# Fewer warm-up products between the filter layers, and three of four steps of the Y network on GpSimd

**Profiler page.** The page is one execution under the profiler, slowest core; times in us unless marked ns, Lnnn a source line. Parts: engine busy times, 40 slices in busy tenths (PEclk is TensorE's granted clock), DMA queues, the critical chain, the costliest instruction groups (busy, mean ns, idle before and its releaser), DMA issues.

```text
span 588.2 us, 11695 instructions
## 1 busy us (share of the span) xinstructions
PE 580.2 (99%) x3781; PEld 520.0 (88%) x3782; DVE 475.1 (81%) x736; ACT 272.7 (46%) x521; POOL 0.2 (0%) x4
## 2 busy tenths in 40 slices
PE   8899999999999999999999999999999999999997
PEld 2799999999999999999999999999999999999996
DVE  5488888888888888888888888888888888888885
ACT  2345455455455454454454454454454454454441
POOL 0000000000000000000000000000000000000000
PEclk9899999999999999999999999999999999999999
DMA  7899999999999999999999999999999999999943
GB/s 251 236 400 412 413 413 416 403 377 404 382 391 387 378 381 398 396 381 390 378 386 394 397 381 389 383 385 391 391 391 392 384 389 390 374 397 378 403 167 143
DMA packets 73399, 218.98 MB, mean 372 GB/s; under 512 B 7408, under 2 KB 24176, under 8 KB 73392
## 3 DMA queue, kind: packets, MB, share of 16 engines
q1 hardware_dynamic: 72560, 218.10, 97.0%
q10 hardware_dynamic: 832, 0.79, 0.7%
HBM read 151.56 MB, written 67.31 MB: 372 GB/s over the span
## 4 chain that ended last, share of the span: by engine, by line
PE 97%; DMA 1%; DVE 1%; issue 0%; ACT 0%
PE psz L245 19%; PE psy L291 15%; PE psy L293 15%; PE psy L292 15%; PE psz L244 10%; PE psz L243 10%; PE psz L242 10%; PE psy L220 1%; DMA t_stage<-filters_reversed 1%; PE psz L235 1%; DMA nets<-networks 0%; DMA filters_reversed<-grow 0%; DVE turns L396 0%; DVE y_out L454 0%; DVE rest L402 0%
## 5 line engine op out<-in xcount | busy, mean ns | idle before, releaser
L344 ACT CAST z_hi<-psz 128x512 fp32r<-128x512 f32 x256 | 150.2, 587 | 292.3 <-PE psz L245 292.3
L437 DVE TENSOR_TENSOR z_lo<-psz,z_hi 128x512 fp32r<-128x512 f32 x256 | 176.5, 690 | 84.4 <-ACT z_hi L344 84.4
L454 DVE SCALAR_TENSOR_TENSOR y_out<-x_side,bias_bc,psy 128x512 f32<-128x512 f32 x256 | 190.1, 743 | 14.6 <-PE psy L293 0.5
L245 PE MATMUL psz<-t_raw,x_raw 128*128 128x128 f32 x1022 | 197.0, 274 | 0.0
L242 PE MATMUL psz<-t_hi,x_hi 128*128 128x256 f32 x511 | 175.7, 344 | 0.0
L291 PE MATMUL psy<-z_hi,t_hi 128*128 128x512 f32 x384 | 162.3, 423 | 0.0
L245 PEld LDWEIGHTS psz<-t_raw,x_raw 128*128 128x128 f32 x1022 | 159.3, 192 | 0.0
L293 PE MATMUL psy<-z_lo,t_hi 128*128 128x512 f32 x384 | 150.6, 392 | 0.0
L292 PE MATMUL psy<-z_hi,t_lo 128*128 128x512 f32 x384 | 149.9, 390 | 0.0
L244 PE MATMUL psz<-t_hi,x_lo 128*128 128x256 f32 x511 | 145.1, 284 | 0.0
L243 PE MATMUL psz<-t_lo,x_hi 128*128 128x256 f32 x511 | 144.3, 282 | 0.0
(11 more groups left out here) (34 smaller groups left out, 38.9 us busy)
## 6 DMA issues: line engine op xcount, KB each, us to landing
x_raw<-x_dram SPq DMA_DIRECT2D x128, 512.0 KB, 8.0
x_side<-x_turned_dram SPq DMA_DIRECT2D x128, 512.0 KB, 8.8
out_dram<-y_out SPq DMA_DIRECT2D x128, 512.0 KB, 7.2
t_stage<-filters_reversed SPq DMA_DIRECT2D x61, 256.0 KB, 8.5
t_stage<-filters_reversed ACTq DMA_DIRECT2D x2, 256.0 KB, 6.6
nets<-networks SPq DMA_DIRECT2D x2, 194.0 KB, 2.6
t_stage<-filters_reversed ACTq DMA_DIRECT2D x2, 128.0 KB, 3.6
filters_reversed<-grow SPq DMA_DIRECT2D x2, 96.0 KB, 2.2
```

The source lines that it names most:

```text
L245: return pe.matmul(ps[:, 0:H], raw, t_raw[:, c, f, :], start=False, stop=True)
L344: nc.scalar.copy(z_hi[:, s, :, a, :], psz[:, s, a, :, :]).then_inc(z_hi_done, 1)
L437: nc.vector.tensor_tensor(z_lo[:, s, :, a, :], psz[:, s, a, :, :], z_hi[:, s, :, a, :].bitcast(F32), ALU.subtract).then_inc(z_lo_done, 1)
L454: nc.vector.scalar_tensor_tensor(out=y_out[:, q, a, :, :], in0=x_side[:, side_slot(q), a, :, :], scalar=scale, in1=psy[:, s, a, :, :], op0 ...
```

**Old kernel.**

| what | value |
|---|---|
| median of 3 runs | 587.72 us (586.92 to 587.94) |
| the profiled execution: its own time, its span | 590.02 us, 588.2 us |
| TensorE busy | 580.2 us (99%) |
| VectorE, ScalarE, GpSimd busy | 475.1, 272.7, 0.2 us |
| first network product; last one (Y, fourth) | starts at 3.30 us; at 13.82 us |
| first product of the main part | starts at 20.13 us |
| one layer's `turns`, `whole`, `rest`, `reduced` on VectorE | 0.41, 0.23, 0.29, 0.23 us |
| sine on ScalarE | 0.31 us |

**Reference program.**

```python
def _implicit_filter(z, w1, b1, w2, b2, w3, b3, wo, freq, t, deltas):
    h = jnp.sin(freq * (z @ w1 + b1))
    h = jnp.sin(freq * (h @ w2 + b2))
    h = jnp.sin(freq * (h @ w3 + b3))
    h = h @ wo
    decay = jnp.exp(-t * jnp.abs(deltas))
    return h * decay
...
hx = _implicit_filter(z, Xw1, ..., Xfreq, t, deltas)
hy = _implicit_filter(z, Yw1, ..., Yfreq, t, deltas)
k = jnp.einsum('ijk,imk->ijmk', hx, hy)[0]
k = jnp.transpose(k, (2, 0, 1))
k_f = jnp.fft.rfft2(k, s=(512, 512)) / 512
u_f = jnp.fft.rfft2(x, s=(512, 512))                 # x: (4, 64, 256, 256)
y = jnp.fft.irfft2(u_f * k_f, s=(512, 512))[..., :256, :256]
out = y + x * bias[:, None, None]
```

**Patch.**

`WARM_START` goes from 4 to 5, `WARM_LAYER` from (2, 3, 3) to (1, 1, 1) and `WARM_END` from 18 to 20. The operands of the warm-up products are a constant column of ones, spread by stride 0, in place of a zeroed tile; the memset of that tile and the wait for it are gone. For the Y network `whole`, `rest` and `reduced` are done by GpSimd; `turns` of both networks, and all four steps of X, stay on VectorE.

```diff
-WARM_START = 4
-WARM_LAYER = (2, 3, 3)
-WARM_END = 18
+WARM_START = 5
+WARM_LAYER = (1, 1, 1)
+WARM_END = 20
...
-        idle = sb("idle", [P, 2 * S], mybir.dt.bfloat16)
+        idle = nc.const_aps.tensor_like(1.0, nets[:, 0, 0:1], mybir.dt.bfloat16)
...
-                    pe.matmul(psy[:, 0, 0, :, :], idle[:, 0:P], idle[:, :], start=True, stop=True)
-
-            pe.wait_ge(idle_ready, 1)
+                    pe.matmul(psy[:, 0, 0, :, :], idle.broadcast_to([P, P]), idle.broadcast_to([P, 2 * S]), start=True, stop=True)
+
             warm_up(WARM_START)
...
+        @block.gpsimd
+        def _(pool):
+            for l in range(LAYERS):
+                pool.wait_ge(mlp_step[1], STEPS * l + 1)
+                nc.gpsimd.tensor_scalar(whole[:, 1, :], turns[:, 1, :], ROUND, ROUND,
+                                        ALU.add, ALU.subtract).then_inc(mlp_step[1], 1)
+                pool.wait_ge(mlp_step[1], STEPS * l + 2)
+                nc.gpsimd.tensor_tensor(rest[:, 1, :], turns[:, 1, :], whole[:, 1, :],
+                                        ALU.subtract).then_inc(mlp_step[1], 1)
+                pool.wait_ge(mlp_step[1], STEPS * l + 3)
+                nc.gpsimd.tensor_scalar(reduced[:, 1, :], rest[:, 1, :], 0.5, -0.5,
+                                        ALU.min, ALU.max).then_inc(mlp_reduced[1], 1)
+
         @block.vector
         def _(dve):
-            nc.vector.memset(idle[:, :], 0.0).then_inc(idle_ready, 1)
...
             for l in range(LAYERS):
-                for f in range(2):
...
+                if l == 0:
+                    dve.wait_ge(rate_ready, 2)
+                dve.wait_ge(mlp_product[1], l + 1)
+                nc.vector.tensor_scalar(turns[:, 1, :], layer_product(l, 1), cols[1][:, l:l + 1],
+                                        rate[:, 1:2], ALU.add, ALU.mult).then_inc(mlp_step[1], 1)
```

More of the change, by code:

```diff
@@ L99, in build_program @@
         psy = ctx.enter_context(nc.psum_tensor("psy", [P, 2, 2, 2, S], F32))
-        idle_ready = sem("idle_ready")
         nets_landed = [sem(f"nets_landed{f}") for f in range(2)]
@@ L391, in _ @@
             for l in range(LAYERS):
-                for f in range(2):
[L393 to L406, removed]
+                if l == 0:
+                    dve.wait_ge(rate_ready, 1)
@@ new lines, in _ @@
+                dve.wait_ge(mlp_product[0], l + 1)
+                nc.vector.tensor_scalar(turns[:, 0, :], layer_product(l, 0), cols[0][:, l:l + 1],
+                                        rate[:, 0:1], ALU.add, ALU.mult).then_inc(mlp_step[0], 1)
+                dve.wait_ge(mlp_step[0], STEPS * l + 1)
+                nc.vector.tensor_scalar(whole[:, 0, :], turns[:, 0, :], ROUND, ROUND,
+                                        ALU.add, ALU.subtract).then_inc(mlp_step[0], 1)
+                dve.wait_ge(mlp_step[0], STEPS * l + 2)
@@ new lines, in _ @@
+                nc.vector.tensor_tensor(rest[:, 0, :], turns[:, 0, :], whole[:, 0, :],
+                                        ALU.subtract).then_inc(mlp_step[0], 1)
+                dve.wait_ge(mlp_step[0], STEPS * l + 3)
+                nc.vector.tensor_scalar(reduced[:, 0, :], rest[:, 0, :], 0.5, -0.5,
+                                        ALU.min, ALU.max).then_inc(mlp_reduced[0], 1)
+                if l == 0:
+                    dve.wait_ge(rate_ready, 2)
+                dve.wait_ge(mlp_product[1], l + 1)
```

**Estimate beforehand.** TensorE bounds the main part, by its start and clock. Start 0.1 to 0.4 us earlier plus 1.8 us of clock sum to 1.9 to 2.2 us, less if the clock comes up late: 585.8 us, range 584.6 to 588.0.

**Outcome.**

| | before | after |
|---|---|---|
| median | 588.05 us (586.92 to 589.96, 22 runs) | 588.94 us (588.55 to 589.89, 22 runs) |
| the profiled execution: time, span | 590.02 us, 588.2 us | 589.81 us, 588.0 us |
| last Y product starts | 13.82 us | 14.10 us |
| closing warm-up products | 18, from 14.18 to 18.24 us | 20, from 14.72 to 21.77 us |
| X rows ready (`t_hi` written) | 19.98 us | 19.97 us |

A forecast was written before the change was run, and what follows sets the result against it.

The forecast's parts named there:

- the clock term of 1.8 us: Behind the main part's start, 20.6 to 24.2 us: 3.6 us of work takes half as long at full clock, 1.8 us.
- the end of the closing products: Prologue: twenty products from near 13.8 us last 6.3 us, to about 20; main part 0.1 to 0.4 us earlier.
- the Y layer's round trip: Y network: GpSimd at 0.4 us a step and lower-clock products make it some 2.85 us, from 2.19.
- this way to slower: GpSimd steps of about 1 us stretch Y layers to 4.6 us; TensorE held until 24.5; 590.3 us; slower's chance 0.14.
- The step on the X rows: Prologue: `grow` of X about 1.1 us earlier, store and load (2.33 and 3.43 us) move along, ready near 19.0.

**Why the prediction was wrong.**

The forecast was 585.8 us, 2 us faster; the kernel took 588.94 us against 588.05, 0.9 us slower.

**The main cause of the slowdown.** With one warm-up product a phase TensorE's clock is still at its lower level when the twenty closing products begin, and with GpSimd in the Y network they begin late, at 14.72 us; so they are not through when the X rows are ready. In the profiled execution they took 0.43 us each until 19.82 us and only then 0.21; together 7.05 us, where eighteen took 4.06 us before. They held TensorE until 21.43 us, and the X rows had been ready since 19.97. With 12 closing products in place of 20 and nothing else changed, the kernel took 587.81 us, 1.13 us less; with the old warm-up counts and GpSimd kept, 587.92 us. Both are level with the kernel before or a little under it. In the four traced kernels with one product a phase the products sped up between 14.9 and 19.8 us, in the three with two or three a phase between 9.5 and 10.5 us; whether the idle time between the phases or the smaller number of products kept the clock low was not tested apart.

**The step that failed: the clock term of 1.8 us.** The prediction took the stretch at half clock behind the first main product, 20.6 to 24.2 us, out of the trace of before and credited the change with it. The trace was right, and the change did remove the stretch from the profile. The size was about right too: traces with such a stretch need 568.0 to 568.1 us from the first main product to the end, those without it 566.5 to 566.6, 1.5 us less. But that execution took 590.02 us, 2 us above the median of its own kernel, and this stretch is most of the reason. Of 35 executions of the kernel before, 26 took 587.42 to 588.66 us with a granted clock of at least 0.998, and nine took 589.58 to 590.91 us with at most 0.997; a second profiled execution of the same kernel, one of 589.74 us at 0.996, shows the same stretch. The median, made of the others, has nothing of it to give back: the 1.8 us came to nothing. The table ahead of the prediction had both numbers, 590.02 and 587.72, side by side; they were not set against each other.

The Trainium skill, in "TensorE: Matmul & The Clock Gate", section "What's actually happening", says that the observation which sets the clock runs freely and is not started anew by a kernel, so that the point of change differs from run to run. The runs here agree: in two profiled executions of the same kernel before, the same three warm-up products of the networks took 1.40 us in one and 0.98 us in the other, where the clock came up among them.

**The second step that failed: the end of the closing products.** The prediction let the twenty start near 13.8 us and run half of them at either clock, 6.3 us, to about 20, so that the main part would start 0.1 to 0.4 us earlier than before. That had the right mechanism and the wrong sizes: in the profiled execution they began at 14.72 us, some twelve of twenty ran at the lower clock, and the main part started 1.3 us later (21.43 against 20.13), by the medians some 0.9 us later. The start was missed because the Y layer's round trip was 3.19 us (7.72 to 10.91) in place of the 2.85 estimated (2.90, by the estimate's own terms): the three GpSimd steps took 0.64, 0.45 and 0.29 us, with about 0.07 us before each. The last Y product therefore came at 14.10, not 13.1 us. The prediction had named this way to slower, closing products that hold TensorE, but tied it to GpSimd steps of 1 us each; 1.38 us for all three were enough.

**The step on the X rows.** Forecast was a `grow` 1.1 us earlier, with store and load moving along. It came 0.45 us earlier (12.89 against 13.34 us), since the X product follows the third Y product in program order and that came at 10.91 in place of 10.2; and the 0.45 us was lost in the store, 2.93 us from issue to the loads that wait for it (13.33 to 16.26) in place of 2.33. The rows were ready at 19.97, as before (19.98). This varies between executions: in the one profiled with 12 closing products, where all ahead of them is the same, the store took 2.14 us and the rows were ready at 19.25. That the early image loads are in the way was shown with all Y steps on VectorE, where `grow` came at 11.40 us and the store took 4.19 us: with 1 MB of image loads moved behind the rows it took 2.15 us, and the kernel went from 0.31 us above the kernel before to 0.38 us below it. The Trainium skill's "DMA: Bandwidth & Descriptors", section "Queues, rings and completion order", says that each DMA engine consumes the descriptors of one issuing engine in their order; the store and the image loads are both issued by SyncE, and these traces agree with that order, but do not tell it from a sharing of the DMA engines.

**What GpSimd costs.** With the old warm-up counts the three steps on GpSimd cost nothing measurable (587.92 against 588.05 us). With the new ones, putting them back on VectorE gave 0.58 us (588.36), and 0.95 us of the median span (586.2 in place of 587.15, and 586.2 before); the closing products then begin at 12.39 in place of 14.72 us and are through at 18.1, before the X rows are ready. So the loss needs both parts of the change: closing products at the lower clock, and a Y network on GpSimd that lets them begin late.

**What stays open.** The executions of the changed kernel range from 588.55 to 589.89 us, and the one with a trace, at 589.81, is near the top: the hold of 1.5 us seen in it (19.97 to 21.43) is larger than that of a typical execution, whose main part starts near 20.6 us by an estimate (the median span of 587.15 us less the 566.5 us that the main part takes in the traces at full clock). The range would follow if the clock rises at different points among the closing products, since all twenty would take 4.3 us at 0.21 us each and 8.5 us at 0.43; this is argued and not shown.

**What to carry to other kernels.**

A profile shows one execution: set its own time against the median before any stretch of it is counted as a gain or a loss, of the kernel after as of the one before, and doubt a stretch of about the size of the gap. Filler products that keep a clock up are work in program order; count them at the lower clock's duration, and let the last of them end before the data that the real work waits for. And moving a small transfer's issue earlier brought nothing here while image loads issued before it were still under way.

**What the runs showed of the hardware.**

On GpSimd the two steps with one input tile, on the same 128x128 f32 shape, took 0.64 us (add, then subtract) and 0.29 us (minimum, then maximum) in every layer, while VectorE needs 0.23 us for both; the step with two inputs took 0.45 against 0.29 us. The Trainium skill's "GPSIMD Engine Reference", section "Engine selection", calls one-input operations roughly as fast as on VectorE and two-input ones about half as fast. By these rows the slowest of the three is a one-input step, 2.8 times VectorE's duration, and the two-input step takes 1.6 times as long; on a tile this small the measurement decides. (The starts of successive steps, 8.96, 9.69 and 10.23 us, bear the durations out.)

The early closing products at 0.43 us stand in windows whose granted clock reads 1.00, so the level in the prologue is to be read from the duration of like products, not from that column.
